# Eleven token norms, each cut into four parts over VectorE, ScalarE and TensorE

## What was changed

Every norm runs in four parts of 16 tiles. VectorE centres part c + 1 while ScalarE squares part c; the sum of the squares, the root and the scaling follow part by part, each with a semaphore. Where a turn follows, TensorE transposes a block as soon as its part is scaled, ScalarE copies a part's blocks between its squares and roots, and the small products of block g - 2 stand behind the transposes of block g. The sums over tokens run by blocks too, in another PSUM bank (`ps[4]` for `ps[0]`). The whitening's turn keeps its order. The diff, cut; the other norms change as the one in `act_conv0` does:

```diff
+        PARTS = 4
+        NPT = NT // PARTS
         def dve_norm(dve, ch, src, dst, scratch, eps):
             width = src.shape[2]
             n = count["dve_norm"] = count["dve_norm"] + 1
-            ch(nc.vector.tensor_reduce(st[:, 0, :], src, AX, ALU.add))
-            ch(nc.vector.tensor_scalar(st[:, 1, :], st[:, 0, :], 1.0 / width, None, ALU.mult))
-            ch(nc.vector.tensor_tensor(dst, src, over(st[:, 1, :], width, 2), ALU.subtract))
-            ch(nc.vector.tensor_tensor(scratch, dst, dst, ALU.mult))
-            ch(nc.vector.tensor_reduce(st[:, 0, :], scratch, AX, ALU.add))
-            nc.vector.tensor_scalar(st[:, 2, :], st[:, 0, :], 1.0 / width, eps, ALU.mult, ALU.add).then_inc(sem("var_ready"), 1)
-            dve.wait_ge(sem("std_ready"), n)
-            ch(nc.vector.reciprocal(st[:, 2, :], st[:, 3, :]))
-            nc.vector.tensor_tensor(dst, dst, over(st[:, 2, :], width, 2), ALU.mult).then_inc(sem("y_ready"), 1)
-            dve.wait_ge(sem("y_ready"), n)
-        def act_std(act):
+            done = PARTS * (n - 1)
+            def centre(c):
+                at = slice(c * NPT, (c + 1) * NPT)
+                ch(nc.vector.tensor_reduce(st[:, 0, at], src[:, at, :], AX, ALU.add))
+                ch(nc.vector.tensor_scalar(st[:, 1, at], st[:, 0, at], 1.0 / width, None, ALU.mult))
+                nc.vector.tensor_tensor(dst[:, at, :], src[:, at, :], over(st[:, 1, at], width, 2), ALU.subtract).then_inc(sem("norm_centred"), 1)
+            def variance(c):
+                at = slice(c * NPT, (c + 1) * NPT)
+                dve.wait_ge(sem("norm_squared"), done + c + 1)
+                ch(nc.vector.tensor_reduce(st[:, 0, at], scratch[:, at, :], AX, ALU.add))
+                nc.vector.tensor_scalar(st[:, 2, at], st[:, 0, at], 1.0 / width, eps, ALU.mult, ALU.add).then_inc(sem("var_ready"), 1)
+            def scale(c):
+                at = slice(c * NPT, (c + 1) * NPT)
+                dve.wait_ge(sem("std_ready"), done + c + 1)
+                ch(nc.vector.reciprocal(st[:, 2, at], st[:, 3, at]))
+                nc.vector.tensor_tensor(dst[:, at, :], dst[:, at, :], over(st[:, 2, at], width, 2), ALU.mult).then_inc(sem("y_ready"), 1)
+            centre(0)
+            for c in range(PARTS):
+                if c + 1 < PARTS:
+                    centre(c + 1)
+                variance(c)
+                if c:
+                    scale(c - 1)
+            scale(PARTS - 1)
+            dve.wait_ge(sem("y_ready"), done + PARTS)
+        def act_norm(act, dst, scratch, copies=None):
             n = count["act_std"] = count["act_std"] + 1
-            act.wait_ge(sem("var_ready"), n)
-            nc.scalar.activation(st[:, 3, :], st[:, 2, :], ACT.Sqrt).then_inc(sem("std_ready"), 1)
-        def pe_turn(pe, n, ready, value):
-            pe.wait_ge(sem(ready), value)
+            done = PARTS * (n - 1)
+            def square(c):
+                at = slice(c * NPT, (c + 1) * NPT)
+                act.wait_ge(sem("norm_centred"), done + c + 1)
+                nc.scalar.activation(scratch[:, at, :], dst[:, at, :], ACT.Square).then_inc(sem("norm_squared"), 1)
+            def root(c):
+                at = slice(c * NPT, (c + 1) * NPT)
+                act.wait_ge(sem("var_ready"), done + c + 1)
+                nc.scalar.activation(st[:, 3, at], st[:, 2, at], ACT.Sqrt).then_inc(sem("std_ready"), 1)
+            square(0)
+            for c in range(PARTS):
+                if c + 1 < PARTS:
+                    square(c + 1)
+                root(c)
+                if copies and c >= 2:
+                    copies(c - 2)
+            if copies:
+                copies(PARTS - 2)
+                copies(PARTS - 1)
+        def normed(norm, tile):
+            return PARTS * (norm - 1) + tile // NPT + 1
+        def pe_turn(pe, n, ready, after=None):
+            def follow(g):
+                if after:
+                    pe.wait_ge(sem("turned_copied"), n * NB + g + 1)
+                    after(g)
             for g in range(NB):
                 k = n * NB + g
+                ready(g * TPB)
                 if k >= 2:
                     pe.wait_ge(sem("turned_copied"), k - 1)
                 for j in range(TPB):
                     mm = nc.tensor.transpose(ps[g % 2][0:C, j * P:(j + 1) * P], Y[:, g * TPB + j, :], ident[:, :])
                 mm.then_inc(sem("turned"), 1)
-        def act_turn(act, n, dst):
-            for g in range(NB):
+                if g >= 2:
+                    follow(g - 2)
+            follow(NB - 2)
+            follow(NB - 1)
+        def act_turn(act, n, dst, part=None):
+            for g in range(NB) if part is None else range(part * NPT // TPB, (part + 1) * NPT // TPB):
...
         def act_conv0(act):
-            act_std(act)
+            act_norm(act, Y[:, :, :], T[:, :, :])
...
         def act_gat(act, l):
-            act_std(act)
-            act_turn(act, (0, 3)[l], ut_block)
+            act_norm(act, Y[:, :, :], T[:, :, :], lambda c: act_turn(act, (0, 3)[l], ut_block, c))
...
-            act_std(act)
+            act_norm(act, agg, tmp16)
...
         def pe_gat(pe, l):
-            pe_turn(pe, (0, 3)[l], "y_ready", (2, 8)[l])
-            pe.wait_ge(sem("turned_copied"), ((0, 3)[l] + 1) * NB)
             pe.wait_ge(sem("gat_w_loaded"), 64 * (l + 1))
-            for t in range(NT):
-                mm = nc.tensor.matmul(ps[2 + t // 32][:, (t % 32) * F:(t % 32 + 1) * F], UT[:, t * P:(t + 1) * P], W_gat, start=True, stop=True)
-            mm.then_inc(sem("node_h"), 1)
+            def project(g):
+                for t in range(g * TPB, (g + 1) * TPB):
+                    mm = nc.tensor.matmul(ps[2 + t // 32][:, (t % 32) * F:(t % 32 + 1) * F], UT[:, t * P:(t + 1) * P], W_gat, start=True, stop=True)
+                if g + 1 == NB:
+                    mm.then_inc(sem("node_h"), 1)
+            pe_turn(pe, (0, 3)[l], lambda t: pe.wait_ge(sem("y_ready"), normed((2, 8)[l], t)), project)
...
-            nc.vector.tensor_scalar(pooled, ps[0][0:C, 0:B], 1.0 / PIX, None, ALU.mult).then_inc(sem("l1_operand"), 1)
+            nc.vector.tensor_scalar(pooled, ps[4][0:C, 0:B], 1.0 / PIX, None, ALU.mult).then_inc(sem("l1_operand"), 1)
+        def pool_block(g):
+            for t in range(g * TPB, (g + 1) * TPB):
+                mm = nc.tensor.matmul(ps[4][0:C, t // TB:t // TB + 1], Y[:, t, :], ones[:, 0:1], start=(t % TB == 0), stop=(t % TB == TB - 1))
+            if g + 1 == NB:
+                mm.then_inc(sem("pooled"), 1)
         def pe_pooled(pe, norm):
-            pe.wait_ge(sem("y_ready"), norm)
-            for t in range(NT):
-                mm = nc.tensor.matmul(ps[0][0:C, t // TB:t // TB + 1], Y[:, t, :], ones[:, 0:1], start=(t % TB == 0), stop=(t % TB == TB - 1))
-            mm.then_inc(sem("pooled"), 1)
+            for g in range(NB):
+                pe.wait_ge(sem("y_ready"), normed(norm, g * TPB))
+                pool_block(g)
...
         def pe_l1ffn(pe):
-            pe_turn(pe, 1, "y_ready", 5)
-            pe.wait_ge(sem("turned_copied"), 2 * NB)
-            pe_pooled(pe, 5)
+            pe_turn(pe, 1, lambda t: pe.wait_ge(sem("y_ready"), normed(5, t)), pool_block)
...
             sp.wait_ge(sem("quads_zero"), 16)
-            sp.wait_ge(sem("y_ready"), 7)
+            sp.wait_ge(sem("y_ready"), normed(7, NT - 1))
...
+            def copies(c):
+                if c == 0:
+                    act.wait_ge(sem("grid_zero"), 1)
+                act_turn(act, 2, grid_block, c)
+            act_norm(act, Y[:, :, :], T[:, :, :], copies)
...
         def pe_l3ffn(pe):
-            pe_turn(pe, 5, "y_ready", 11)
-            pe.wait_ge(sem("turned_copied"), 6 * NB)
-            for t in range(NT):
-                mm = nc.tensor.matmul(ps[2][:, t * 8:(t + 1) * 8], UT[:, t * P:(t + 1) * P], Wg, start=True, stop=True)
-            mm.then_inc(sem("l3_logits"), 1)
+            def gate_logits(g):
+                for t in range(g * TPB, (g + 1) * TPB):
+                    mm = nc.tensor.matmul(ps[2][:, t * 8:(t + 1) * 8], UT[:, t * P:(t + 1) * P], Wg, start=True, stop=True)
+                if g + 1 == NB:
+                    mm.then_inc(sem("l3_logits"), 1)
+            pe_turn(pe, 5, lambda t: pe.wait_ge(sem("y_ready"), normed(11, t)), gate_logits)
```

More of the change, by code:

```diff
@@ L1292, in act_l1ffn @@
         def act_l1ffn(act):
-            act_std(act)
-            act_turn(act, 1, ut_block)
+            act_norm(act, Y[:, :, :], T[:, :, :], lambda c: act_turn(act, 1, ut_block, c))
             for k in range(2):
@@ L1299, in act_l1ffn @@
             act_l1experts(act)
-            act_std(act)
+            act_norm(act, acc, T[:, :, :])
         def pe_l1ffn(pe):
-            pe_turn(pe, 1, "y_ready", 5)
-            pe.wait_ge(sem("turned_copied"), 2 * NB)
-            pe_pooled(pe, 5)
+            pe_turn(pe, 1, lambda t: pe.wait_ge(sem("y_ready"), normed(5, t)), pool_block)
             pe.wait_ge(sem("l1_operand"), 5)
@@ L1449, in act_deform @@
```

(12 more changed lines are left out.)

## The program it belongs to

```python
def _ln_c(v, eps=1e-06):
    m = jnp.mean(v, axis=1, keepdims=True)
    s = jnp.var(v, axis=1, keepdims=True)
    return (v - m) / jnp.sqrt(s + eps)

def _ln_t(v, eps=1e-05):
    m = jnp.mean(v, axis=-1, keepdims=True)
    s = jnp.var(v, axis=-1, keepdims=True)
    return (v - m) / jnp.sqrt(s + eps)
...
    x = x + _L0_conv_ref(_ln_c(x), ...)
    t = t + _L0_ffn_ref(_ln_t(t), ...)   # graph attention; a layer norm of 16 scores per token inside
    x = x + _L1_conv_ref(_ln_c(x), ...)  # channel gate from the mean over an image's pixels
    t = t + _L1_ffn_ref(_ln_t(t), ...)   # routes by the mean over an image's tokens; a norm at its end
    x = x + _L2_conv_ref(_ln_c(x), ...)  # deformable convolution
    t = t + _L2_ffn_ref(_ln_t(t), ...)   # graph attention; a layer norm of 16 scores per token inside
    x = x + _L3_conv_ref(_ln_c(x), ...)  # whitening
    t = t + _L3_ffn_ref(_ln_t(t), ...)   # top 2 of 8 experts by x @ Wg
```

## Where the time went without the edit

| what | before |
|---|---|
| median of three runs | 5018.78 us (5018.64 to 5024.31) |
| profiled execution: time / span | 5020.66 us / 5018.9 us |
| busy in the span: PE, DVE, ACT, POOL | 52%, 58%, 30%, 44% |
| chain that ended last: PE, DVE, POOL, issue, ACT | 43%, 17%, 15%, 10%, 10% |
| granted TensorE clock, first graph attention: turn (518.4 to 530.6 us) / products (530.6 to 556.0 us) | 0.83 / 0.54 |
| granted TensorE clock, last layer: turn (4573.3 to 4585.5 us) / products (4585.5 to 4611.0 us) | 0.82 / 0.55 |

### Its profile

One profiled execution on the slowest core, in us unless ns is written; L12 is line 12 of the kernel. 1 busy time (PEld: TensorE's weight loads), 2 busy tenths in 40 slices (PEclk: granted clock), 3 DMA queues, 4 the chain that ended last, 5 costly groups with the idle time before them and its releaser, 6 DMA issues.

```text
span 5018.9 us, 67034 instructions
## 1 busy us (share of the span) xinstructions
PE 2634.5 (52%) x16461; PEld 1844.0 (37%) x16461; DVE 2918.4 (58%) x5917; ACT 1520.4 (30%) x3900; POOL 2225.4 (44%) x2161
## 2 busy tenths in 40 slices
PE   5500466666664835322222221466666664844898
PEld 2200455555553332122122221355555553334222
DVE  4599366666666353473566666366666666345444
ACT  1100255555553312000000000255555553410444
POOL 1000277777773000177888883277777773000000
PEclk9755555555555956655555555555555555965999
DMA  3000211111110010422222221211111110000000
GB/s 112 19 0 0 25 8 8 8 8 8 8 8 4 1 23 0 99 76 87 73 77 79 79 80 43 24 8 8 8 8 8 8 8 4 1 10 17 1 1 17
DMA packets 142659, 133.93 MB, mean 27 GB/s; under 512 B 86505, under 2 KB 122089, under 8 KB 141529
## 3 DMA queue, kind: packets, MB, share of 16 engines
q0 software_dynamic: 75776, 91.03, 9.9%
q1 hardware_dynamic: 66776, 41.58, 3.6%
HBM read 102.71 MB, written 21.36 MB: 25 GB/s over the span
## 4 chain that ended last, share of the span: by engine, by line
PE 43%; DVE 17%; POOL 15%; issue 10%; ACT 10%; SPq 1%; DMA 1%; DVEq 1%; POOLq 0%; ACTq 0%
PE ps L880 16%; POOL ARENA L1357 13%; PE ps L1143 4%; PE ps L864 4%; PE ps L1162 4%; PE ps L871 3%; ACT Y L814 2%; ACT T L814 2%; ACT T L819 2%; ACT Y L819 2%; POOL got_s L525 2%; PE ps L432 2%; DVE ARENA L639 2%; DVE ARENA L640 2%; PE ps L1148 1%
## 5 line engine op out<-in xcount | busy, mean ns | idle before, releaser
L525 POOL DMA_INDIRECT got_s<-tab_s,idx_s x1504 | 1421.9, 945 | 582.1 <-issue 479.3
L1357 POOL DMA_INDIRECT ARENA<-quads,idx_q x576 | 755.0, 1311 | 281.9 <-issue 268.8
L810 ACT ACTIVATE ARENA<-ARENA,lo_s 128x128 bf16<-128x128 f32 x1504 | 480.5, 390 | 35.3 <-ACT lo_s L806 0.7
L880 PE MATMUL ps<-T 128*128 128x160 f32 x1504 | 465.8, 491 | 6.1 <-DVE T L741 6.1
L880 PE MATMUL ps<-Y 128*128 128x160 f32 x1504 | 462.0, 488 | 3.2 <-DVE Y L741 3.2
L1083 DVE TENSOR_TENSOR ARENA<-ARENA,ps 128x512 f32<-128x512 f32 x390 | 250.5, 684 | 302.0 <-ACT ARENA L1111 302.0
L1507 PE MATMUL ps<-ident,ARENA 128*128 128x128 f32 x256 | 69.6, 428 | 673.9 <-DVE ARENA L1422 673.9
L880 PEld LDWEIGHTS ps<-T 128*128 128x128 f32 x1504 | 395.0, 330 | 6.5 <-issue 6.5
L880 PEld LDWEIGHTS ps<-Y 128*128 128x128 f32 x1504 | 391.9, 328 | 4.1 <-issue 3.8
L1418 DVE TENSOR_TENSOR ARENA<-ARENA 128x2304 f32<-128x2304 f32 x64 | 163.8, 2560 | 373.2 <-DMA ARENA<-quads,idx_q 373.2
L1111 ACT ACTIVATE ARENA<-ps,cols 128x512 f32<-128x512 f32 x390 | 247.0, 684 | 317.2 <-PE ps L1143 317.1
(11 more groups left out here) (393 smaller groups left out, 5472.6 us busy)
## 6 DMA issues: line engine op xcount, KB each, us to landing
got_s<-tab_s,idx_s POOLq DMA_INDIRECT x1504
quads<-zerob SPq DMA_DIRECT2D x1, 9344.0 KB, 31.5
ARENA<-quads,idx_q POOLq DMA_INDIRECT x576, 2.7
BIG<-BIG SPq DMA_DIRECT2D x4, 2048.0 KB, 12.4
quads<-Y SPq DMA_DIRECT2D x128, 64.0 KB, 1.7
X<-in_x_tok SPq DMA_DIRECT2D x1, 2048.0 KB, 8.1
ARENA<-in_L_src SPq DMA_DIRECT2D x2, 1024.0 KB, 5.0
ARENA<-in_L_dst SPq DMA_DIRECT2D x2, 1024.0 KB, 7.6
```

The costliest lines, as they stand in the source:

```text
L525: nc.gpsimd.indirect_dma_start(got_s[s][:, t, :], None, tab_s, bass.IndirectOffsetOnAxis(idx_s[s][:, t:t + 1].bitcast(U32), 0)).then_inc(s ...
L810: nc.scalar.activation(apart[:, t, :], iota_lo, ACT.Abs, bias=lo_s[s][:, t:t + 1], scale=-1.0).then_inc(sem(f"apart_ready{l}"), 1)
L880: mm = nc.tensor.matmul(ps[4 + q % 2][:, 0:HI * ROW_S], lo_hot[s][:, t, :], spread[s][:, t].rearrange("q i f -> q (i f)"), start=False, st ...
L1357: nc.gpsimd.indirect_dma_start(got_q[s][:, k, :, :].rearrange("q d c -> q (d c)"), None, quads, bass.IndirectOffsetOnAxis(idx_q[s][:, k:k ...
```

## Measured

The edit saved 0.52% of the run time.

The changed kernel takes 4994.55 us (median of five runs, 4985.75 to 4997.0) against 5018.78 us before (five runs, 5015.22 to 5024.31): 24 us less, a ratio of 0.9948 with a 95% interval of 0.9934 to 0.9963. That is half a per cent faster, clear of the scatter and in the direction that was forecast, but 28 us short of the 4967 us that the prediction named, and outside its range of 4945 to 4988.

What follows compares the result with a forecast made beforehand. Engines taking turns around each norm were taken as the path, with overlap as the gain: 20 + 10 + 11 + 10 + 3 - 5 = 49 us less, plus 3 for the clock, giving 4967 us, range 4945 to 4988.

Steps and rivals of the forecast that it cites:

- Products 10 us earlier in each of four stages: Graph attentions, last layer and sums behind a turn: overlapping TensorE's transposes and products with the norm ends each about 10 us earlier.
- Mixed work keeps the higher clock longer, some 3 us more: TensorE's mixed transposes and products: might keep the full clock longer than products alone (0.54), put at 3 us gained.
- Switching as the cause: Follow-up theory for TensorE's alternation: each pair of switches costs 0.6 us; alternating by four blocks should give about 4972 us.
- Sums straight behind a norm, 11 us: Token sums directly after a norm: a quarter of their 13.79 us stays, 11 us less with the norm's 0.8.
- VectorE's own passes, 0.8 us per norm over 64 values: Wide norms on VectorE: estimated 22.8 us each in quarters, 0.8 less; four other wide norms give 3 in all.
- The norms over 16 values, 2.5 us longer each: Two norms over 16 values: quarter passes of 0.42 us, more small operations and a late root cost 5 us together.
- A faster turn gives nothing more in the deformable convolution, only its norm 0.8 us: Deformable convolution: stores wait for the whole norm, so only the norm's 0.8 us is gained, nothing from its turn.
- The way to slower, a lockstep of turn, copy and product at 3.4 us a block: Four stages: blocks of 3.4 us with hand-offs lose 10 us per stage, 5050 us; slower given 0.04.

## Afterwards

### Why the prediction was right in its direction and wrong in its size

**The main cause.** The change made the kernel 24 us faster instead of 52 because TensorE, which now alternates in four stages between four transposes and the small products of an earlier block, took 2.81 us for such a block where the forecast had 2.2, and ran all of it at the lower clock. In the first graph attention it started 11.5 us earlier and took 9.8 us longer (2.8 of them a wait for the first copies, which was forecast), at a granted clock of 0.50 throughout, although it was busy for 37.45 of 37.50 us; with the transposes in one unbroken run, as before, they had 0.83 and the first 2 us of products 1.00. At the higher clock the same block, in the same order, took 1.52 us. Putting only the products back behind the whole turn, and leaving the norm in four parts with early transposes, gave 4962.08 us: the alternation lost 32 us. The alternation without the four parts gave 5032.76 us, slower than before.

**Products 10 us earlier in each of four stages: wrong, the step that failed.** The forecast reckoned with the lower clock, and in a graph attention priced 14 blocks of transposes at 0.61 us and 16 of products at 1.6 us, 34 us in all. The block took 2.81 us, 0.99 and 1.82, in both graph attentions, so the four stages gave 1.7, 2.4, 2.4 and 1.9 us, 8 instead of 40. The largest part of the gap is the 0.61 us. It was read at the lower clock already, but it is the time of four weight loads as the profile lists them, and not the time until TensorE can begin something else: in an unbroken run at the lower clock four transposes took 0.91 us from start to start (3.65 us for 16). The 1.6 us were a mean over 25.45 us of products of which the first 2 us had run at the higher clock; at the lower clock alone they took 1.74 us (6.94 us for four blocks). Together that makes 2.65 us, and the remaining 0.16 us came with the alternation. So the forecast was too low for the clock that it assumed, and it did not see that the new order would take from the transposes the higher clock that the old order had given them.

**Mixed work keeps the higher clock longer, some 3 us more: wrong, with the opposite sign.** The alternating stretch had 0.50 throughout, less than the 0.54 of the products before. With extra transposes that kept TensorE busy ahead of the blocks (4976.37 us), the first block of transposes and projections took 1.52 us at the higher clock; but after the second such block the clock was back at 0.50, and a block at 2.81 us. The page TensorE: Matmul & The Clock Gate of the Trainium skill says in its Part 1 that "the default state is throttled, and activity releases the throttle". The traces agree in part: after 295 us without work the first transposes ran at 0.50, and behind 64 extra transposes the clock was 1.00. But being busy alone did not release it here, at 37.45 of 37.50 us busy and 0.50. In this, the measurement decides.

**Switching as the cause: a rival that explains only a small part.** That each pair of changes between transposes and products costs 0.6 us would explain the 2.81 us as well, and a kernel that alternates by four blocks came out where that rival put it, at 4966.45 us. Its rows say otherwise: at the low clock a block still took 2.65 us, so the switches are worth 0.16 us, and most of the gain came with longer runs of transposes and a higher clock behind them, at which four blocks of products took 3.7 us instead of 6.9. From the first copies to VectorE's read of the last product the changed kernel took 7.8 us longer in the first graph attention than the one with the products behind the turn; by these rows an estimated 2.3 us of that are the alternation as such, and 5.5 the clock.

**Sums straight behind a norm, 11 us: near in size, by two errors that partly cancel.** The stage of the channel gate, where the sums over tokens follow a norm with no turn between, fell from 53.8 to 44.0 us, 9.7 less. A quarter of the 13.79 us of sums was to be left behind the norm, 3.4 us; VectorE waited 6.39 us instead of 14.04, so the overlap gave 7.6 us instead of 10.3. The norm gave 2.1 us instead of 0.8.

**VectorE's own passes, 0.8 us per norm over 64 values: too small.** At the end of the second layer such a norm took 21.5 us (1968.47 to 1989.99) instead of 23.6, 2.1 less. The whitening's norm gave as much, the first convolution's 0.9, and the deformable convolution's lost 1.1: 4 us from these four norms, where the forecast had 3. The forecast reckoned with more gaps; but in the trace a pass of one part starts about 0.1 us before an independent pass of another part ends.

**The norms over 16 values, 2.5 us longer each: too large.** They took 8.7 us instead of 7.6, 1.1 longer.

**A faster turn gives nothing more in the deformable convolution, only its norm 0.8 us: right on the turn, wrong on the norm.** The stage took 1111.5 us against 1111.6. Its stores wait for the whole norm, and this norm took 28.0 us instead of 26.9: one small operation of VectorE, 0.17 us elsewhere, took 6.73 us there (3.55 before) and ended together with a memset of 7.80 us on GpSimd.

**The way to slower, a lockstep of turn, copy and product at 3.4 us a block: not what happened.** TensorE did not wait for copies in the steady part, but 2.81 us a block went half of the way from 2.2 to 3.4.

Left open: why, with TensorE kept busy ahead of the blocks, the clock held to the end where sums over tokens alternate with the transposes (1.11 us a block against 1.94 at the low clock), and fell where the products of the graph attention or of the last layer's gate do. No run separates what differs between them. Nor does any run account for the last few us between these steps and the 24 us of the whole: 8 in the four stages, 9.7 in the channel gate, 4 in the other norms over 64 values and a loss of 2 in those over 16 make some 20 us.

### What to carry to other kernels

Read a price per block from start to start, at one clock, and not from the busy time of one kind of record: four transposes were listed with 0.61 us of weight loads and took 0.91. Price an overlap on TensorE at the clock that the new order of work will be granted, not at the clock of the old one: here an unbroken run of transposes had 0.84 and the first products behind it ran at the higher clock too, and with small products put between them both had 0.50. Here the early parts were worth keeping and the fine alternation was not: with the products behind the turn the same norms gave some 55 us instead of 24.

### What the runs showed of the hardware that was not expected

TensorE can be busy all the time and stay at the lower clock: 37.45 of 37.50 us at 0.50 with transposes and 16-column products in turn, and 41.82 of 41.90 us in the kernel with the norm in one part. Small products over weights that change each time took hardly more than their weight loads, and these follow the clock: 32 of them took 3.70 us at 1.00, with 3.67 us of loads, and 6.90 us at 0.50, with 6.88. On ScalarE a square over 128x1024 took 1.06 us, beside 1.22 for a pass of that size on VectorE. Taking squares and copies between the roots brought no table load of its own after a norm's first root: there were 7 loads ahead of the 44 roots, each ahead of a norm's first, as many as ahead of the 11 roots before, and one more ahead of the first square of all.
